# A two-layer attention kernel: own slots for the first q/k units, ones rows by ScalarE, bias rows in four pieces, weight set-up later

### What does this kernel compute?

```python
xn = _layernorm(x)
x = x + attn0(xn, Wq, bq, Wk, bk, Wv, bv, Wo, bo) + ffn0(xn, Wr, U, V, attr, Wa)
xn = _layernorm(x)
x = x + attn1(xn, Wq, Wk, Wv, Wo) + (_layernorm(xn) @ sign(W).T * max(abs(W)) * gamma + beta)
```

### What was edited?

1. The first four units of stage 0 get slots of their own, in `PT`, which is not in use yet (`unit_slot`). Units 4 and 5 take the two slots of `proj` without a wait.
2. Pool no longer writes the ones rows of `KS`. ScalarE writes them in 16 steps (`ones`, one for each head: exponentials of 0 times a row of cosines, 3 partitions by 1024), placed behind the second parts of unit 3. TensorE waits for them where a group's scores begin in stage 0.
3. Pool's bias is cut into four pieces of two token tiles each, each behind its own normalised rows; each `ffn` step waits for its own piece.
4. `init` 0 now follows the third part of the last unit of stage 1, so `init`, `wmax` and `fold` move from stage 0's start to where stage 1 is prepared.
5. In the plan, `wmax` costs 13000 (1000 before) and `send` 760 (100 before), and pieces of the bias are due later.

The core of the diff:

```diff
-    job("dve", ("init", 0), 2400, 60e3, [("sp", ("weights", 1))])
-    job("pool", ("wmax",), 1000, 0.0, [("dve", ("init", 0))])
+    job("dve", ("init", 0), 2400, 60e3, [("sp", ("weights", 1)), ("pool", ("third", 1, NW - 1))])
+    job("pool", ("wmax",), 13000, 60e3, [("dve", ("init", 0))])
+    for h in range(HEADS):
+        job("act", ("ones", h), 1050, 50e3 + 3e3 * h, [("act", ("second", 0, 3))] + [("act", ("ones", h - 1))] * (h > 0))
...
-        job("pool", ("bias", k), 4600, at(0.1), [("dve", ("norm", k, i)) for i in range(4)]
-            + ([("dve", ("fold",))] if l else [("sp", ("weights", 1))]))
+        for i in range(4):
+            job("pool", ("bias", k, i), 1200, at(0.3 + 0.04 * i), [("dve", ("norm", k, i))]
+                + ([("dve", ("fold",))] if l else [("sp", ("weights", 1))]))
...
-            job("act", ("send", k, g), 100, -1.0, [("act", ("rows", k, g))] + gone, 3500.0)
+            job("act", ("send", k, g), 760, -1.0, [("act", ("rows", k, g))] + gone, 3500.0)
...
+        def unit_slot(k, c):
+
+            return PT[:, 0, c, :] if k == 0 and c < NW // 2 else proj[:, c % 2, :]
...
-            pool.memset(KS[KR:KM, :], 1.0).then_inc(ones_ok, 1)
-            pool.wait_ge(ones_ok, 2)
...
-            def bias(k):
-                pool.wait_ge(*normed.upto(k, NT))
+            def bias(k, i):
+                pool.wait_ge(*normed.upto(k, 2 * i + 2))
...
-                xs = x[:, k % 2, :, :]
-                row = brow[:, 1 if STAGES[k][1] == 0 else 2, :].unsqueeze(1).broadcast_to([P, NT, D])
+                xs = x[:, k % 2, 2 * i:2 * i + 2, :]
+                row = brow[:, 1 if STAGES[k][1] == 0 else 2, :].unsqueeze(1).broadcast_to([P, 2, D])
...
+            def ones_below_keys(h):
+                if h == 0:
+                    act.wait_ge(w_in["qk"], W_IN["qk"])
+                act.activation(KS[KR:KM, h * T:(h + 1) * T], cos[KR:KM, :], ACT.Exp, scale=0.0).then_inc(keys_ok, 1)
...
-                if c >= 2:
+                if c >= 2 and (k or c >= NW // 2 + 2):
                     dve.wait_ge(*part3.upto(k, c - 1))
...
-                dve.tensor_tensor(proj[:, c % 2, :], bank, rope_b[:, :], ALU.add).then_inc(emptied, 1)
+                dve.tensor_tensor(unit_slot(k, c), bank, rope_b[:, :], ALU.add).then_inc(emptied, 1)
...
-                if i == 0:
-                    dve.wait_ge(*biased.upto(k, 1))
+                dve.wait_ge(*biased.upto(k, (i // 2 if STAGES[k][1] == 0 else i) + 1))
...
-                    if k == 0 and g == 0:
-                        pe.wait_ge(ones_ok, 2)
+                    if k == 0:
+                        pe.wait_ge(keys_ok, (g + 1) * GH)
```

More of the change, by code:

```diff
@@ L183, in plan @@
                 job("pe", ("ffn", k, n), mm(1024, 4), due + 4e3, [("act", ("gT", k, n))], PE_LAG)
-                job("dve", ("ffn", k, n), 430, due + 4e3, [("pe", ("ffn", k, n)), ("pool", ("bias", k))])
+                job("dve", ("ffn", k, n), 430, due + 4e3, [("pe", ("ffn", k, n)), ("pool", ("bias", k, n // 2))])
         else:
@@ L187, in plan @@
                 job("pe", ("ffn", k, i), mm(1024, 4), at(0.35 + 0.1 * i), xt + [("dve", ("fold",))], PE_LAG)
-                job("dve", ("ffn", k, i), 960, at(0.35 + 0.1 * i), [("pe", ("ffn", k, i)), ("pool", ("bias", k))])
+                job("dve", ("ffn", k, i), 960, at(0.35 + 0.1 * i), [("pe", ("ffn", k, i)), ("pool", ("bias", k, i))])
         gone = [("pe", ("pv", k - 1, NG - 1, NPV - 1))] if k else []
@@ L237, in plan @@
                 free += [("pe", ("st", o // NEX // NG, o // NEX % NG, o % NEX)) for o in last_u]
-                job("pe", ("st", k, g, u), mm(n * w, 1) + 60 * n * (kb >= 4 * half), due, [("act", ("send", k, g))] + free, PE_LAG)
+                job("pe", ("st", k, g, u), mm(n * w, 1) + 60 * n * (kb >= 4 * half), due, [("act", ("send", k, g))] + free
+                    + ([("act", ("ones", (g + 1) * GH - 1))] if k == 0 and u == 0 else []), PE_LAG)
                 v = PVS.index((half, kb))
@@ L612, in first_rest @@
                 pool.wait_ge(*part1.upto(k, c + 1))
-                pool.tensor_tensor(proj[:, c % 2, :], proj[:, c % 2, :], parts[:, 0, kind, hf * BANK:(hf + 1) * BANK],
+                pool.tensor_tensor(unit_slot(k, c), unit_slot(k, c), parts[:, 0, kind, hf * BANK:(hf + 1) * BANK],
                                    ALU.subtract).then_inc(rest1.sem, 1)
@@ L619, in third_part @@
                 pool.wait_ge(*part2.upto(k, c + 1))
-                pool.tensor_tensor(parts[:, 2, kind, tok], proj[:, c % 2, :], parts[:, 1, kind, tok],
+                pool.tensor_tensor(parts[:, 2, kind, tok], unit_slot(k, c), parts[:, 1, kind, tok],
                                    ALU.subtract).then_inc(part3.sem, 1)
@@ L703, in first_part @@
                         act.wait_ge(*turn.upto(k, 0))
-                act.activation(parts[:, 0, kind, hf * BANK:(hf + 1) * BANK], proj[:, c % 2, :], ACT.Copy).then_inc(part1.sem, 1)
+                act.activation(parts[:, 0, kind, hf * BANK:(hf + 1) * BANK], unit_slot(k, c), ACT.Copy).then_inc(part1.sem, 1)
             def second_part(k, c):
@@ L708, in second_part @@
                 act.wait_ge(*rest1.upto(k, c + 1))
-                act.activation(parts[:, 1, kind, hf * BANK:(hf + 1) * BANK], proj[:, c % 2, :], ACT.Copy).then_inc(part2.sem, 1)
+                act.activation(parts[:, 1, kind, hf * BANK:(hf + 1) * BANK], unit_slot(k, c), ACT.Copy).then_inc(part2.sem, 1)
             def gates(k):
@@ L762, in attention_turned @@
                                ACT.Copy).then_inc(bank_empty["act"], 1)
-            run = {"wz": gate_exp, "sqrt": square_root, "xT": tokens_turned, "first": first_part, "second": second_part,
+            run = {"wz": gate_exp, "ones": ones_below_keys, "sqrt": square_root, "xT": tokens_turned, "first": first_part, "second": second_part,
                    "moe": gates, "gT": hidden_turned, "send": send_maxima, "e": later_scale, "exp": exponentials,
```

10 lines of the change are left out of this document (5 added, 5 removed).

### What did one profiled run look like?

The page is one execution under the profiler, slowest core; times in us unless marked ns, Lnnn a source line. Parts: engine busy times, 40 slices in busy tenths (PEclk is TensorE's granted clock), DMA queues, the critical chain, the costliest instruction groups (busy, mean ns, idle before and its releaser), DMA issues.

```text
span 1554.6 us, 26942 instructions
## 1 busy us (share of the span) xinstructions
PE 1466.3 (94%) x10398; PEld 816.4 (53%) x10398; DVE 1136.1 (73%) x2546; ACT 846.7 (54%) x1661; POOL 238.8 (15%) x196
## 2 busy tenths in 40 slices
PE   4599989999999999999899999999999999999997
PEld 3345445565556554565445654556455655457444
DVE  7887887776776677757787688867677678785851
ACT  2115544547575755656444465454766576565664
POOL 6211302003021302013011021100302130201000
PEclk9779999999999999999999999999999999999999
DMA  5124040040304003140400503004021300304000
GB/s 184 37 45 83 2 83 2 1 83 2 83 2 83 1 17 67 25 113 2 83 2 1 123 16 73 11 1 83 2 51 34 82 2 2 83 4 107 2 2 28
DMA packets 44094, 66.27 MB, mean 43 GB/s; under 512 B 7328, under 2 KB 18880, under 8 KB 43968
## 3 DMA queue, kind: packets, MB, share of 16 engines
q1 hardware_dynamic: 40800, 63.77, 18.2%
q10 hardware_dynamic: 3168, 0.79, 0.2%
HBM read 9.23 MB, written 4.19 MB: 9 GB/s over the span
## 4 chain that ended last, share of the span: by engine, by line
PE 81%; DVE 9%; ACT 5%; issue 2%; DMA 1%; POOL 1%; ACTq 0%; SPq 0%; POOLq 0%; DVEq 0%
PE WB L1040 24%; PE O L1187 16%; PE WB L1140 15%; PE ST L1165 14%; ACT PT L744 4%; PE ST L1168 3%; PE WB L1143 3%; DVE mxa L978 2%; PE WB L1195 2%; DVE mxb L978 1%; PE WB L1065 1%; DMA KS<-parts 1%; PE WB L1203 1%; DVE attn L1012 1%; PE WB L1106 1%
## 5 line engine op out<-in xcount | busy, mean ns | idle before, releaser
L744 ACT ACTIVATE PT<-ST 128x512 f32<-128x512 f32 (+1 forms) x1216 | 626.3, 581 | 338.4 <-PE ST L1168 258.4
L978 DVE TENSOR_REDUCE mxa<-WB 128x1 f32<-128x512 f32 (+3 forms) x864 | 526.8, 662 | 116.9 <-PE WB L1143 72.2
L1165 PE MATMUL ST<-QS,KS 99*128 99x512 bf16 (+3 forms) x1536 | 433.7, 330 | 16.8 <-ACT PT L744 11.7
L1140 PE MATMUL WB<-KS,QS 96*128 96x512 bf16 (+3 forms) x1536 | 437.0, 333 | 7.9 <-DVE attn L1012 4.6
L1187 PE MATMUL O<-PT,Vaug 128*17 128x512 f32 (+3 forms) x3072 | 287.4, 492 | 5.4 <-ACT PT L744 4.2
L978 DVE TENSOR_REDUCE mxb<-WB 128x1 f32<-128x384 f32 (+3 forms) x352 | 212.7, 633 | 49.8 <-PE WB L1143 49.2
L1165 PEld LDWEIGHTS ST<-QS,KS 99*128 99x128 bf16 x1536 | 147.5, 98 | 170.6 <-ACT PT L744 73.2
L1140 PEld LDWEIGHTS WB<-KS,QS 96*128 96x128 bf16 x1536 | 148.4, 99 | 152.2 <-DVE mxa L978 34.6
L1143 PE MATMUL WB<-negmask,identb 128*128 128x128 bf16 x1024 | 200.8, 223 | 0.0
L1168 PE MATMUL ST<-negmaskT,identb 128*128 128x128 bf16 x1024 | 198.2, 220 | 0.0
L1187 PEld LDWEIGHTS O<-PT,Vaug 128*17 128x17 f32 x3072 | 70.8, 97 | 152.3 <-issue 100.4
(11 more groups left out here) (139 smaller groups left out, 1341.7 us busy)
## 6 DMA issues: line engine op xcount, KB each, us to landing
QS<-parts SPq DMA_DIRECT2D x96, 256.0 KB, 5.0
KS<-parts SPq DMA_DIRECT2D x96, 256.0 KB, 5.0
x<-in_x SPq DMA_DIRECT2D x4, 1024.0 KB, 5.6
out<-x SPq DMA_DIRECT2D x8, 512.0 KB, 2.9
QS<-nmT ACTq DMA_DIRECT2D x32, 24.0 KB
w_q<-in_w_q SPq DMA_DIRECT2D x2, 256.0 KB, 6.1
w_k<-in_w_k SPq DMA_DIRECT2D x2, 256.0 KB, 6.0
cos<-in_cos SPq DMA_DIRECT2D x1, 512.0 KB, 5.2
```

The source lines that it names most:

```text
L744: act.activation(PT[:, q % PT_SLOTS, j:j + n, 0:wd], src, ACT.Exp, scale=float(SCALE[STAGES[k][1]])).then_inc(exp_done.sem, 1)
L978: dve.tensor_reduce(dst, bank, AX.X, ALU.max).then_inc(emptied, 1)
L1140: mm = pe.matmul(bank[:, q * wd:(q + 1) * wd], QS[0:KR, h + qb * P:h + (qb + 1) * P], KS[0:KR, h + seg * BANK:h + seg * BANK + wd], start= ...
L1165: mm = pe.matmul(ST[:, o + i * wd:o + (i + 1) * wd], KS[0:KM, h + kb * P:h + (kb + 1) * P], QS[0:KM, h + q0:h + q0 + wd], start=True, stop ...
```

### What were the times without the change?

| | |
|---|---|
| median of three executions | 1558.54 us |
| profiled execution: its time | 1556.33 us |
| profiled execution: its span | 1554.6 us |
| TensorE busy | 1466.3 us (94%) |
| VectorE busy | 1136.1 us (73%) |
| ScalarE busy | 846.7 us (54%) |
| Pool busy | 238.8 us (15%) |

### Faster or slower?

Change in run time: -1.5%.

| | before | changed |
|---|---|---|
| median of the runs (us) | 1558.49 (1558.18 to 1559.67, 4) | 1536.09 (1531.59 to 1537.23, 4) |
| profiled execution, its span (us) | 1556.33, 1554.6 | 1531.59, 1529.9 |

The ratio is 0.985 (95% interval 0.9829 to 0.987): faster, by 22.4 us of the medians, 24.7 of the two profiled executions. The forecast was 1541.0, or 17.5 us less than before.

A forecast was written before the change was run, and what follows sets the result against it. VectorE, standing behind Pool's memset, bounds the start; TensorE bounds from 230 us on. First scores at 106.3 for 121.1, plus 3.6 more work done, less 0.9, give 17.5 us: 1558.5 - 17.5 = 1541.0 us, range 1534 to 1550.

The forecast's parts named there:

- The stall: Start of stage 0: without Pool's memset, VectorE's L830 falls from 9.64 to 0.17 us, all behind it 9.47 us earlier.
- rival of a first-use cost: L830 at the start was slow for another reason, so the stall stays: 1550 us, chance 0.04.
- Units and Pool behind them: Stage 0 start: six VectorE units in a row end at 37.78 us, Pool's third part of unit 3 at 36.3.
- The stack: Stage 0: its 12 DMAs follow unit 3's third part; data there between 49.0 and 54.5 us, nearly what is late next.
- The ones: ScalarE's ones rows, stage 0: 1.02 us each, thirteen and the gating's exponential ready at 48.4 us; VectorE waits 1.4 us.
- First maxima, TensorE free, first scores: Stage 0: first group's maxima start at 55.3 us, TensorE free at 75.3, first scores at 106.3; 17.5 us gained.
- What follows: From the third group on: same lists, TensorE bounds, nothing more added to the 17.5 us; bias pieces worth 0 to 2.6.
- more comes: Rival: with VectorE ahead, TensorE's 6.0 us of idling from 121 to 230 us go too: 23.5 gained, 1535, chance 0.10.
- The number: Whole kernel: median 1541.0 us, 17.5 less than before; 1534 to 1550 holds 8 in 10.
- No more idling behind 230: Sign: from 230 us on TensorE idles no more than before, when it idled 40 us there.
- Slower, by the pieces: Rival: 28 bias pieces in stages 1 to 7, 32.8 us, block VectorE's normalised rows, then TensorE: 1566 us, chance 0.05.
- 1 us and more beside the pieces: Sign of being wrong: `norm` steps of 1 us and more beside Pool's pieces, with TensorE idle behind them.

The follow-up runs named there:

- the memset alone: The kernel before with one part of the change: ScalarE writes the ones rows, Pool has no memset; 1549.24 us, ratio 0.9942.
- the set-up early again: The changed kernel with the weight set-up (largest weight, signs, fold) planned at the start again; 1537.05 us, ratio 0.9865.
- the repeat: The changed kernel run once more, unaltered, to see its spread; 1533.50 us, ratio 0.9841 to the kernel before.

### Why was the prediction right, point by point?

- *The stall* (9.47 us): right. 9.64 became 0.17, the first unit starts at 18.51 (forecast 18.94), and the memset alone is worth 9.9 us, 7.4 when it is put back. The rival of a first-use cost is out: the stall returns with the memset.
- *Units and Pool behind them*: right. The sixth unit ends at 37.15 (37.78), the third part of unit 3 at 35.84 (36.3).
- *The stack*: right in the range (49.0 to 54.5), read out by 53.15, and it did become what is late next: TensorE waits 10.4 us for it, VectorE 0.61 for TensorE.
- *The ones*: 1.02 us was taken, 0.95 measured from one to the next (1.04 each by itself). The Trainium skill ("ScalarE: Activation LUTs", What ACT_TABLE_LOAD costs) had given an estimate of 0.95: the trace agrees. With that and a start at 34.17 (34.7 forecast) VectorE waited 0.77 us for the exponential and not 1.4.
- *First maxima, TensorE free, first scores*: 55.3, 75.3 and 106.3 forecast; 54.23, 74.32 and 105.22 measured, each 1.0 to 1.1 us early. At equal work 18.6 us, where 17.5 was said: the 1.1 us of VectorE's earlier maxima.
- *What follows*, taken as 0: the term that was mis-sized. The lead grows by 8.9 us up to the third group. By the stretch rows (121.15 to 217.36 before, 105.22 to 189.88 after) TensorE idles 5.1 us before and 2.1 after, 3.0 less. Its half clock (0.91 of 57.07 us, 0.97 of 52.81) takes 2 x 0.09 x 57.07 = 10.3 us before and 3.2 after, which at half speed costs 5.1 and 1.6: 3.6 less. Of the other 2.3 some 1.4 are the work that it has still to do at that place, and 0.9 are not assigned. So the rival "more comes" was right on this stretch: half of its 6.0 us of idling went, and about as much of half clock with it. With the set-up early again the third group is 8.9 us later, so the deferred set-up, with the order that the planner makes of it, has its part in this; how much of it lasts to the end (3.5 in the medians) the intervals leave open.
- *The same term, the other way*: 5.8 us go in stage 4, 5.6 of them TensorE's busy time at the lower clock. The reason for the nothing was that the lists are the same from the third group on (but for single places, as the section on the change has it). That was wrong: in the two traces some 470 of the 9464 matmuls behind it, 5%, stand elsewhere in the order, and the router of stage 5 is among them. The order is not the whole of it either: with the memset alone 3.3 us go at that place with the order of before. The sum, 18.6 + 8.9 + 1.0 - 5.8 + 2.1 = 24.8, is the profiled 24.7; the medians have 22.4, since the profiled run of the changed kernel is its shortest.
- *The number*: 1536.09 lies in the range, but nearer to the 1535 of "more comes" (chance 0.10) than to the forecast's 1541 (0.70), and the repeat, at 0.9841 of the kernel before, is at the range's lower edge. That the error is no larger is in part luck: a gain of 8.9 and a loss of 5.8, neither of them in the sum, partly cancel.
- *No more idling behind 230*: right in what it says. From the third group to the end TensorE idles 41.1 us before and 39.9 after; it did not say that TensorE could lose time while busy. From the third group to the end the changed kernel takes 2.8 us longer (1340.0 for 1337.2).
- *Slower, by the pieces*: the mechanism is there, 592 ns a normalised row for 407, 11.8 us of the 32.8 that were its bound, and "1 us and more beside the pieces" was seen, but no TensorE idle behind it. So nothing reached the path, and one bias a stage is no faster. By the Trainium skill's rule ("SBUF — State Buffer", Who interferes with whom) a Pool instruction and a VectorE one that takes the port pair it shares with Pool exclude each other: the trace agrees, and shows the side that no row had before, that shorter pieces block more often (13 rows of VectorE behind 32 pieces, five splits behind 8 long ones in the kernel before; the prediction's "once a stage" is five stages of eight).

What is not shown: why the clock falls at the router in one profile and not in another. Two waits of 0.6 us ahead went with it each time, and without them it fell in one profile and not in two; no run has those waits with other matmuls behind them (in the kernel before, waits of 0.26 and 0.86 us at 944.34 and 945.59 ahead of scores and maxima went with no fall: its stretch row has 1.00). Nor is the gain of the whole divided among its parts: undone one by one, the memset costs 7.4 us, the set-up 3.5, the slots and the pieces of the bias 1 to 5 with intervals that overlap, and the costs and due times of the plan (part 5) were not undone.

### What carries over to other kernels?

An instruction of a few numbers that takes microseconds, where the same one takes 0.17 elsewhere, may be waiting for another engine: compare its end with the ends there, and take away the other instruction, not this one. A forecast along the critical engine can hold to a microsecond and still miss what the new order does later: after any change of order compare the two kernels stretch by stretch at equal places in the program, with busy time, idle time and granted clock apart. Where a stretch has the same instructions, the same idle time and more busy time, look at the clock and at what TensorE did just ahead of it; and look for the same order in a second profile before you call the order the cause.

### What did the runs show of the hardware?

- A Pool memset of 3 partitions (3 x 16384, 13.75 us) holds a VectorE instruction of 8 numbers a partition for 9.57 us, until it ends.
- The sixteen ones steps hold ScalarE for 15.3 us (12.40 + 2.94), about as long as the memset held Pool (13.75), and VectorE's sixth unit runs beside them at the others' pace (its rotation at 34.20 takes 1.51 us).
- Two waits of 0.63 and 0.65 us ahead of 32 small matmuls went with some 10.6 us at the lower clock (0.92 of 66.40 us), 5.6 us of TensorE's time. Without those waits the same matmuls took 3.65 and 3.71 us for 6.98 in two profiles, and 4.46 in a third, in which the clock fell in their midst.
- Pool's bias in 32 pieces of 1.3 us lengthens VectorE's normalised rows from 407 to 592 ns on average; in 8 operations of 4.5 us it lengthens none of them.
